# Wq slabs requested one by one, group 2's Q' loaded behind the keys, exponentials of group 1 between copies, one transposed square per FFN slab

### Which function is being tuned?

```python
xn = _layernorm(x, axis=-1)                      # (4, 4096, 2048)
# attention
K = einsum('bse,ae->bsa', xn, Wk); Q = einsum('bse,ae->bsa', xn, Wq); V = einsum('bse,ae->bsa', xn, Wv)
scores = einsum('bqa,bka->bqk', Q, K) / sqrt(2048)
probs = softmax(where(causal, scores, -inf))
attn = round(einsum('bqk,bka->bqa', probs, V) * 10000) / 10000
# FFN; fake_quant(x, 8, axes): s = amax(|x|, axes) / 127 (1 where amax is 0); round(x / s) * s
y = einsum('bsd,df->bsf', fake_quant(xn, 8, -1), fake_quant(kernel, 8, 0)) + fake_quant(bias, 8, -1)
ffn = fake_quant(relu(y), 8, -1)
return x + attn + ffn
```

### What does the change do?

It has four parts.

1. GpSimd requests each of the Wq slabs 10 to 15 by itself, slab e once 4e - 8 jobs of the M stage are done (jobs 32, 36, 40, 44, 48, 52), with its casts of xn in between. Before, slabs 10 to 13 were requested together after job 32, slab 14 after job 44 and slab 15 after job 48. The first job that reads slab e is job 4e.
2. Q' of group 2 (2 MB) is requested ahead of the first ring load of stage D of group 2, and no longer right behind Q' of group 1.
3. Of the four rows of exponentials of group 1, ScalarE does two in stage D and the other two in the following stage F of group 0, after the first and the third copy of a transposed block of P.
4. For each FFN slab TensorE transposes one spread square of 128x128 (the maximum), not two (127/maximum and maximum/127); VectorE takes the reciprocal, the factor 127 and the factor 1/127 behind the transpose, on 128x128.

```diff
@@ buffers
-    v.spread = m.f32("R", 75, 256)
+    v.spread = m.f32("R", 75, 128)
+    v.rcb = m.f32("R", 75, 256)[:, 128:256]
@@ sync_program
     load_qp(1)
-    load_qp(2)
...
-        if stage == "D" and part == 0 and G == 3:
-            q.wait_ge(s.pH, 4 * OUT_FIRST[2])
-            load_qp(3)
+        if stage == "D" and part == 0 and G >= 2:
+            if G == 3:
+                q.wait_ge(s.pH, 4 * OUT_FIRST[2])
+            load_qp(G)
         if stage != "H":
             ring_load(q, d, u, items[r])
@@ gpsimd_program
-    for n in range(5):
-        cast_xn(n)
-    g.wait_ge(s.pA, 32)
-    for e in range(10, 14):
+    n = 0
+    for e in range(10, 16):
+        while XN_JOB[n] - 2 < 4 * e - 8:
+            cast_xn(n)
+            n += 1
+        g.wait_ge(s.pA, 4 * e - 8)
         load_wq(e)
-    for n in range(5, 10):
-        cast_xn(n)
-    g.wait_ge(s.pA, 44)
-    load_wq(14)
-    cast_xn(10)
-    g.wait_ge(s.pA, 48)
-    load_wq(15)
...
-    for n in range(11, 15):
+    for n in range(n, 15):
         cast_xn(n)
@@ tensor_program
             t.wait_ge(s.dsc, z + 1)
-            for h in range(2):
-                p = t.transpose(m.bank(4 + z % 2)[:, 128 + 128 * h:256 + 128 * h], u.spread[:, 128 * h:128 * h + 128],
-                                u.identf)
-            p.then_inc(s.pmx, 1)
+            t.transpose(m.bank(4 + z % 2)[:, 128:256], u.spread, u.identf).then_inc(s.pmx, 1)
@@ scalar_program
+    def exp_row(G, j):
+
+        a.wait_ge(s.dneg, 2 * G + 1 + j // 2)
+        for k, (b, nb, half) in enumerate(exps(G, j)):
+            w = 256 if half else 512
+            h = home(G, b)
+            a.activation(u.sb[:, h:h + nb, j, 0:w], u.s[:, h:h + nb, j, 0:w], AF.Exp,
+                         bias=u.neg[G % 2][:, j:j + 1], scale=RSQ,
+                         accum_out=u.l[G % 2][:, 2 * j + k:2 * j + k + 1]).then_inc(s.aexp, 1)
...
                 a.activation(dst, m.bankb(6 + k % 2, 512), AF.Copy).then_inc(s.aE, 1)
+            if Ge == 1 and i in (0, 2):
+                exp_row(1, 2 + i // 2)
         if stage == "D":
-            for j in range(4):
...
+            for j in range(2 if G == 1 else 4):
+                exp_row(G, j)
@@ vector_program
-        v.reciprocal(u.colrec, u.colm2).then_inc(s.dch, 1)
-        v.tensor_scalar(u.spread[:, 128:256], u.ones, u.colm2, 1.0 / 127.0, op0=ALU.mult, op1=ALU.mult)
-        v.wait_ge(s.dch, k + 2)
-        v.tensor_scalar(u.spread[:, 0:128], u.ones, u.colrec, 127.0, op0=ALU.mult, op1=ALU.mult).then_inc(s.dsc, 1)
-        return k + 2
+        v.tensor_scalar(u.spread, u.ones, u.colm2, None, op0=ALU.mult).then_inc(s.dsc, 1)
+        return k + 1
...
-        v.tensor_copy(u.scb[:, 128 * z:128 * z + 128], m.bank(4 + z % 2)[:, 256:384])
-        v.tensor_tensor(x, x, m.bank(4 + z % 2)[:, 128:256].rearrange("p (o f) -> p o f", o=1).broadcast_to(
-            [128, 16, 128]), op=ALU.mult).then_inc(s.dch, 1)
+        v.reciprocal(u.rcb, am).then_inc(s.dch, 1)
+        v.tensor_scalar(u.scb[:, 128 * z:128 * z + 128], am, 1.0 / 127.0, None, op0=ALU.mult)
         v.wait_ge(s.dch, k + 1)
+        v.tensor_scalar(u.rcb, u.rcb, 127.0, None, op0=ALU.mult).then_inc(s.dch, 1)
+        v.wait_ge(s.dch, k + 2)
+        v.tensor_tensor(x, x, u.rcb.rearrange("p (o f) -> p o f", o=1).broadcast_to([128, 16, 128]),
+                        op=ALU.mult).then_inc(s.dch, 1)
+        v.wait_ge(s.dch, k + 3)
         v.tensor_scalar(x, x, MAGIC, None, op0=ALU.add).then_inc(s.dfk, 1)
-        return k + 1
+        return k + 3
```

More of the change, by code:

```diff
@@ L101, in buffers @@
     v.colmax = m.const(1)
-    v.colrec = m.const(1)
     v.colm2 = m.const(1)
@@ L1068, in slab_scales @@
         v.wait_ge(s.dch, k + 1)
-        v.reciprocal(u.colrec, u.colm2).then_inc(s.dch, 1)
-        v.tensor_scalar(u.spread[:, 128:256], u.ones, u.colm2, 1.0 / 127.0, op0=ALU.mult, op1=ALU.mult)
-        v.wait_ge(s.dch, k + 2)
-        v.tensor_scalar(u.spread[:, 0:128], u.ones, u.colrec, 127.0, op0=ALU.mult, op1=ALU.mult).then_inc(s.dsc, 1)
-        return k + 2
+        v.tensor_scalar(u.spread, u.ones, u.colm2, None, op0=ALU.mult).then_inc(s.dsc, 1)
+        return k + 1
     def slab_quant(z, k):
         x = chunk3(u.fk[z % 4], 128)
+        am = m.bank(4 + z % 2)[:, 128:256]
         v.wait_ge(s.pmx, 2 * z + 2)
```

### Where does the old version spend its time?

One profiled execution on the slowest core, in us unless ns is written; L12 is line 12 of the kernel. 1 busy time (PEld: TensorE's weight loads), 2 busy tenths in 40 slices (PEclk: granted clock), 3 DMA queues, 4 the chain that ended last, 5 costly groups with the idle time before them and its releaser, 6 DMA issues.

```text
span 1488.1 us, 20149 instructions; the slowest of 8 cores (1469.2 to 1488.1 us)
## 1 busy us (share of the span) xinstructions
PE 1436.1 (97%) x7616; PEld 701.1 (47%) x7616; DVE 665.6 (45%) x1104; ACT 394.4 (27%) x480; POOL 192.8 (13%) x218
## 2 busy tenths in 40 slices
PE   5999898999999999999998999999999999999998
PEld 2445444544444444444453554444444444454443
DVE  0056576547875147676751401266630112550036
ACT  0036555523323223434441311021101000520100
POOL 3012111100000033434320000001110000110010
PEclk9999999999999999999999999999999999999999
DMA  9987978745453166696569944597776546997693
GB/s 146 168 208 226 237 235 255 242 160 177 148 177 124 64 226 226 204 333 212 193 204 332 321 176 170 133 179 241 264 246 232 205 170 118 222 302 263 148 181 125
DMA packets 84062, 304.84 MB, mean 205 GB/s; under 512 B 6912, under 2 KB 31616, under 8 KB 69248
## 3 DMA queue, kind: packets, MB, share of 16 engines
q0 software_dynamic: 23264, 117.48, 32.1%
q1 hardware_dynamic: 33824, 135.73, 27.9%
q10 hardware_dynamic: 26880, 50.34, 9.6%
HBM read 270.01 MB, written 75.50 MB: 232 GB/s over the span
## 4 chain that ended last, share of the span: by engine, by line
PE 85%; DMA 8%; ACT 2%; issue 2%; DVE 2%; POOL 1%; ACTq 0%; DVEq 0%; SPq 0%; POOLq 0%
PE pspool L873 15%; PE pspool L814 15%; PE pspool L854 15%; PE pspool L768 14%; PE pspool L741 14%; PE pspool L718 7%; DMA xnTo<-pool 2%; PE pspool L703 2%; DMA pool<-wq 2%; PE pspool L677 2%; DMA pool<-xnTx 2%; PE pspool L832 1%; ACT pool L894 1%; PE pspool L793 1%; DMA pool<-fker 1%
## 5 line engine op out<-in xcount | busy, mean ns | idle before, releaser
L814 PE MATMUL pspool<-pool 128*128 128x512 bf16 (+1 forms) x1152 | 239.3, 370 | 5.7 <-DMA pool<-xnTx 5.7
L873 PE MATMUL pspool<-pool 128*128 128x512 bf16 x1024 | 229.8, 379 | 0.0
L741 PE MATMUL pspool<-pool 128*128 128x512 bf16 x1024 | 227.2, 381 | 0.0
L768 PE MATMUL pspool<-pool 128*128 128x512 bf16 x1024 | 223.6, 379 | 0.0
L854 PE MATMUL pspool<-pool 128*128 128x512 bf16 (+3 forms) x1152 | 218.4, 352 | 0.0
L814 PEld LDWEIGHTS pspool<-pool 128*128 128x128 bf16 x1152 | 112.7, 98 | 128.2 <-issue 9.4
L718 PE MATMUL pspool<-pool 128*128 128x512 bf16 x768 | 171.3, 381 | 0.4 <-ACT pool L908 0.4
L1148 DVE TENSOR_SCALAR_CACHE_REDUCE pool<-pspool 128x512 f32<-128x512 f32 x56 | 38.7, 692 | 274.2 <-PE pspool L814 274.2
L854 PEld LDWEIGHTS pspool<-pool 128*128 128x128 bf16 x1152 | 108.9, 98 | 109.9 <-issue 0.2
L741 PEld LDWEIGHTS pspool<-pool 128*128 128x128 bf16 x1024 | 100.6, 98 | 116.1 <-issue 2.2
L768 PEld LDWEIGHTS pspool<-pool 128*128 128x128 bf16 x1024 | 99.5, 98 | 117.3
(11 more groups left out here) (84 smaller groups left out, 1031.8 us busy)
## 6 DMA issues: line engine op xcount, KB each, us to landing
pool<-xnS SPq DMA_DIRECT2D x36, 1024.0 KB, 10.1
pool<-wv POOLq DMA_DIRECT2D x24, 1024.0 KB, 14.3
pool<-xnTo SPq DMA_DIRECT2D x20, 1024.0 KB, 6.1
pool<-xnTx SPq DMA_DIRECT2D x20, 1024.0 KB, 8.6
pool<-xo SPq DMA_DIRECT2D x16, 1024.0 KB, 9.5
pool<-fker POOLq DMA_DIRECT2D x16, 1024.0 KB, 6.6
pool<-xx POOLq DMA_DIRECT2D x16, 1024.0 KB, 7.9
pool<-xo POOLq DMA_DIRECT2D x16, 1024.0 KB, 15.3
```

Of the source, the lines that this page charges most:

```text
L741: p = t.matmul(chunk3(m.bank(b), 128), u.m[c][:, 128 * e:128 * e + 128], chunk3(u.xnT[G % 2], E)[:, :, 128 * c:128 * c + 128], start=c == ...
L768: p = t.matmul(m.bank(b), u.nxl[n % 4][:, 128 * c:128 * c + 128], u.nk[:, E * c + 512 * f:E * c + 512 * f + 512], start=c == 0, stop=c == ...
L814: p = t.matmul(chunk3(m.bank(bk, 256 if half else 512), 128), lhs, rhs, start=c == 0, stop=c == NCH - 1)
L873: p = t.matmul(m.bank(bk), u.pv[g % 2][:, 512 * c + 128 * j:512 * c + 128 * j + 128], wv[:, 512 * c:512 * c + 512], start=c == 0, stop=c = ...
```

### What were the times without the change?

| | |
|---|---|
| time, median of 3 | 1489.71 us (1485.93 to 1547.71) |
| the profiled execution: its time, its span | 1489.69 us, 1488.1 us |
| spans of the 8 cores in it | 1469.2 to 1488.1 us |
| busy in the span: TensorE matmuls, VectorE, ScalarE, GpSimd | 1436.1 us (97%), 665.6 (45%), 394.4 (27%), 192.8 (13%) |
| chain that ended last | PE 85%, DMA 8%, ACT 2%, issue 2%, DVE 2%, POOL 1% |

### What was expected?

The prediction took TensorE, busy 97% of the span, to bound the kernel. Its terms, 4 + 6.5 + 2 + 2.5 = 15 us on the slowest core, were cut to 12 us, giving 1477 us, range 1467 to 1488.

### Did it help?

The edit saved 0.98% of the run time.

| | before | after |
|---|---|---|
| time, median (lowest to highest) | 1488.57 us (1485.93 to 1547.71, 6 executions) | 1473.52 us (1471.63 to 1474.54, 6 executions) |
| ratio | | 0.9902, 95% interval 0.9888 to 0.9915 |
| profiled execution: time, span | 1489.69 us, 1488.1 us | 1474.39 us, 1472.9 us |
| spans of the 8 cores in it | 1469.2 to 1488.1 us | 1459.6 to 1472.9 us |
| busy in the span: TensorE, VectorE, ScalarE | 1436.1, 665.6, 394.4 us | 1430.1, 679.2, 394.4 us |

The change made the kernel faster by 1.0%, about 15 us. In some executions the cores of one die show a lower granted clock and the kernel takes longer (1547.71 us is taken for one of them); ratios and core means leave these out.

What follows compares the result with a forecast made beforehand.

Steps and rivals of the forecast that it cites:

- the exponentials: Group 1's rows of exponentials: the 2.2 us wait goes, with 1 us of clock, less a possible new wait: 2 us.
- the squares: FFN slabs: half of TensorE's 6.2 us for transposing squares, 3.1 us, is taken off; counted as 2.5 us.
- the 2 MB of Q' of group 2: Scores waiting for keys behind this load: 5 us of the 5.7 us wait plus 1.5 of 2.9 us of clock.
- The paced Wq requests: M stage: transposes' 10.5 us wait for ScalarE's casts and 3.6 us of clock; 4 of 9.6 us counted.
- Half of the 6.2 us is taken off TensorE: Transposes of spread squares per FFN slab: dropping one of two saves TensorE 3.1 us.
- stays: FFN slabs: the 2.4 us wait beside the squares hangs on a late slab and remains unchanged.
- has room in that stage: FFN slabs: VectorE gains small steps from the squares change, but was said to have spare time for them.
- The strongest way to the other side: VectorE's longer serial chain makes TensorE wait about 2 us for each of 16 slabs: net loss, 1505 us.

### Why was the prediction right, and where its terms were wrong?

The forecast was 1477 us, in a range of 1467 to 1488; the kernel takes 1473.5 us. The direction and the size were right. The terms summed to 15 us on the slowest core, of which 3 were taken off because another core might become the slowest; the gain was 15 us, as nothing had to be taken off: the waits removed stood on all 8 cores. That the sum of the terms came out is in part luck: the exponentials gave 2.1 us more than counted and the squares 3.0 us less.

The main cause of the gain is the 2 MB of Q' of group 2 that no longer stand ahead of the keys of group 1 while the DMA engines are full. With this move alone the kernel took 0.9961 of its time (0.9946 to 0.9976), the mean span of the cores fell by 7.3 us, and the two stages of scores fell from 70.7 to 64.6 us. With half of the bytes moved the wait for keys was 1.1 us per core, against 4.8 us with none moved and nothing with all. The forecast counted 6.5 us here (5 of wait, 1.5 of clock): right in mechanism and size. It did not see a new wait for Q' of group 1, 2.3 to 2.8 us on four cores, which cost 1.1 us per core; probably the keys, moved up, share the DMA engines with it, but no run isolates that. The rest of the fall, about 2.3 us, is mostly the clock, more than the 1.5 counted, and made up for it.

The exponentials were counted at 2 us: a wait of 2.2 us, 1 us of clock, less a new wait of about 1. The step that failed is the size: the stage fell by 4.1 us, in the whole change as with this part alone (24.6 to 20.5 us), as no new wait came, and after the wait eight matmuls had taken up to 2.34 us (granted clock 0.51) where they take 1.25. The part alone brought the kernel to 0.9978 (0.996 to 0.9997).

The paced Wq requests were counted at 4 us: transposes no longer wait for ScalarE, which its stores hold up beside four slabs, and the clock stays up. The M stage fell by 4.0 us between the two traces, but by 3.2 between the means of two kernels with paced requests and six without. The clock came as forecast: between 140 and 200 us it was 1.00 on all 8 cores, where it had been 0.93 to 0.97. The waits moved more than they went: those for ScalarE's casts fell from 7.7 to 3.5 us per core, those for its copies of transposed blocks rose from 8.0 to 9.3 (together 15.6 to 12.8), and over the whole stage ScalarE waits for its stores nearly as long as before (13.0 us per core, 14.0 before). Alone the paced requests gave 2.5 us of mean span, ratio 0.9975 (0.9962 to 0.9987), for the next stage, Q', was then about 1.5 us longer.

The squares were counted at 2.5 us and gave none that shows: the Q' stage went from 227.3 to 227.8 us in the whole change. Three statements failed. "Half of the 6.2 us is taken off TensorE" took the sum of records for time: the records of short transposes overlap, and a square costs 0.11 us in the chain of waits, not 0.19, so 16 of them are 1.8 us. The Trainium skill says, in Perfetto Trace Analysis, section Tensor Engine Instruction (MATMUL, LD_WEIGHTS), that a record begins with the prefetch and that its end is estimated; the trace agrees, as two squares with records of some 276 ns each took 0.22 us together.

The other two are that the wait for a late slab "stays" and that VectorE "has room in that stage". The wait does hang on a late slab, but it grew from 0.6 to 2.2 us per core. Without its second squares TensorE comes to that slab 1.2 us sooner, 133.9 instead of 135.1 us into the stage, and spends there as a wait what it has saved. And VectorE's busy share says nothing of its way from the late slab to the next square, which grew from 8.5 to 9.4 us: the reciprocal on 128x128 takes 0.95 us where that on 128x1 took 0.16. With one square and no wide reciprocal that way was 8.5 us again, and the wait was 1.0 us per core; seven of eight cores took 225.4 us in the mean for the stage, and the eighth, whose slab came some 3 us later, 230.4. The clock behind the longest waits adds to it: on one core of the kernel after, 0.61 of full clock over the 2.9 us behind a wait of 3.11. Whether the paced Wq requests have a part is open: alone they brought the wait to 1.8 us with a later slab, but in the whole change the slab came no later than before (126.7 us into the stage, 126.9 before). The Trainium skill, VectorE: DVE Perf Modes, section First, the fixed hardware budget, says that the reciprocal is an iterated divide; the trace agrees in so far as it takes 950 ns beside 228 ns of a multiplication on the same tile.

The strongest way to the other side was this very mechanism, VectorE's longer chain, priced at 2 us for each of 16 slabs (32 us; less the gains of 15 that makes about 1507 us, where the forecast wrote 1505). It came about, but on at most two slabs of a core: all waits for squares together are 2.2 us and not 32.

What stays open: the three parts that pay bring 13.0 us of mean span one by one (7.3 + 3.2 + 2.5), and the whole change brought 14.8 (from 1481.2 us in the one execution of before whose cores are known there to 1466.4; beside the experiments the kernel before had 1483.0 and 1479.6). The product of the three ratios is 0.9914, at the edge of the interval of the whole, 0.9888 to 0.9915. Whether the parts help each other could not be told at this precision.

### What carries over to other kernels?

Look where the DMA engines are full and ask which bytes in the queue are needed last: moving 2 MB behind the keys won 6 to 7 us without moving a byte less. Look for the clock behind a wait of TensorE: one of 2.2 us cost 4.1 us in all here, while another of 2.38 us cost nothing beside itself. Price short operations of TensorE by their spacing in the chain and not by their records, and a step handed to another engine by that engine's place in the loop of dependencies, not by its busy share. And time that TensorE saves ahead of a late load turns into waiting for it.

### What did the runs show of the hardware that was not expected?

The length of a wait alone does not tell what the clock costs behind it. On the same core 9 matmuls took 4.00 us after 4.76 us idle (granted clock 0.50) and 2.10 us after 1.43 us (1.00), and after 2.38 us idle the clock was 1.00 too; but in the stage that mixes matmuls and transposes it fell to 0.73 and 0.51 after 2.20 us. A reciprocal on 128x128 out of PSUM takes 950 ns, 5.8 times that on 128x1 (164 ns), while a multiplication on the same tile takes 228 ns. And 1 MB taken out of the way of a full set of DMA engines shortened the wait for the load behind it by 3.7 us per core, of which 0.4 are TensorE's own later arrival: close to the 3.2 us that 1 MB takes at 326 GB/s.
